# Ones-products behind the states, in the projections' banks, with two reorderings on GpSimd and VectorE

### Which function is being tuned?

```python
proj = hidden_states @ in_proj_w.T
gate, xBC, dt = jnp.split(proj, [INTER, INTER + CONV_DIM], axis=-1)
xBC = silu(causal_conv4(xBC) + conv_b)
x, Bm, Cm = jnp.split(xBC, [INTER, INTER + NG * SS], axis=-1)
# _ssd, by chunk c and head h
scores = jnp.einsum('bclhn,bcshn->bchls', Cc, Bc) * Lmat
Ydiag = jnp.einsum('bchls,bcshp->bclhp', scores, xdt)
states = jnp.einsum('bclhn,bchl,bclhp->bchpn', Bc, decay_states, xdt)
# prev[c + 1] = prev[c] * chunk_decay[c] + states[c]
Yoff = jnp.einsum('bclhn,bchpn,bchl->bclhp', Cc, prev, jnp.exp(cs))
Y = (Ydiag + Yoff).reshape(Bsz, S, H, P) + x * D[None, None, :, None]
# then, by group of 1024 channels
yg = y * jax.nn.silu(gate)
rstd = rsqrt(mean(yg_g ** 2, axis=-1) + EPS)
out = ((yg_g * rstd) * norm_w) @ out_proj_w.T
```

### What was edited?

TensorE's order in c = 2 and 3: the ones-product comes behind the second half of y and the states, directly ahead of the second out-projection; it and the second out-projection of each chunk take banks of the projections' ring (0 to 2) in place of banks 5 to 7. VectorE computes D*x + YD first into `ytmp`, then YO*growth in place, then adds the two; what frees the y banks for TensorE is the second of these (`s_ye`) and no longer the third (`s_yf`, which is gone). In c = 2 and 3 its first half of y stands between the two conv blocks, `mean_square` behind the second half, and `add_out` behind the state. GpSimd makes both low parts of y ahead of the power, and ScalarE both high parts ahead of the remaining conv activations. Hunks that only drop or rename semaphores are left out.

```diff
--- before.py
+++ after.py
...
@@ -212,12 +212,15 @@
         def xp_order():
             order = []
             for t in range(LAST + 1):
+                w = step_units(t)[2]
                 for c in range(NC):
+                    if (t, c) == (LAST, 2):
+                        order += [("T", 0, kt) for kt in range(KT)]
                     order += [s for s in step_slices(t, c) if s[0] != "out"]
-            order += [("T", 0, kt) for kt in range(KT)] + [("A", 0, 0)]
+                    if c >= 2 and w is not None:
+                        order += [("ssq", w, c - 2), ("out", w, O_AT[c][1])]
             for b in range(BATCH):
-                if b:
-                    order.append(("A", b, 0))
+                order.append(("A", b, 0))
                 for o in range(OT):
                     order += [("w1", b, o), ("w3", b, o)]
                     if b == 0 and o == T_MID1:
@@ -236,13 +239,10 @@
                     if v is not None:
                         order += [("gram", v), ("btr", v)] if c == 0 else []
                         order += [("xt", v, c, 0), ("xt", v, c, 1)]
-                    states = [("st", v, c, 0), ("st", v, c, 1)] if v is not None and c + 1 < NC else []
-                    if c < 2:
-                        order += states
-                    elif w is not None:
-                        order += [("out", w, O_AT[c][0]), ("ssq", w, c - 2)] + states + [("out", w, O_AT[c][1])]
-                    else:
-                        order += states
+                    if c >= 2 and w is not None:
+                        order.append(("out", w, O_AT[c][0]))
+                    if v is not None and c + 1 < NC:
+                        order += [("st", v, c, 0), ("st", v, c, 1)]
             return order
 
         M = m_order()
@@ -253,6 +253,10 @@
 
         def m_bank(what):
             return bank[5 + M_AT[what] % MB]
+
+        def out_bank(w, c):
+
+            return m_bank(("out", w, c)) if ("out", w, c) in M_AT else xp_bank(("out", w, c))
 
         def next_chunk(t, c):
 
@@ -443,6 +447,8 @@
                 elif kind == "aux":
                     d = AUX(k)
                     pool.wait_ge(s_lo, n_lo["w3", a, k])
+                    if a == 0 and k == 0:
+                        pool.wait_ge(s_rstd, n_rstd[NU - 1, 1])
                     up = wo_h[32:64, d, 0:AUX_A2]
                     pool.tensor_tensor(up, raw[32:64, n % RAW, 0:AUX_A2], up.bitcast(fp32), ALU.subtract).then_inc(s_aux, 1)
                     pool.wait_ge(s_aux, n_tile[a, k])
@@ -515,9 +521,9 @@
                     if not ring and v is not None and c + 1 < NC:
                         decayed(v, c)
                     if w is not None:
-                        rstd(w, c - 2)
                         y_low(w, z, 0)
                         y_low(w, z, 1)
+                        rstd(w, c - 2)
 
             pool.wait_ge(s_half, 1)
             for s in RING[:2]:
@@ -706,14 +712,13 @@
                     if follows is not None:
                         for q in range(4):
                             clamped(*follows, q)
+                if a is not None:
+                    y_high(w, z, 0)
+                    y_high(w, z, 1)
                 for k in waiting:
                     conv_silu(u, k)
-                if a is not None:
-                    y_high(w, z, 0)
                 if len(ring) <= 4 and follows is not None:
                     decays(*follows)
-                if a is not None:
-                    y_high(w, z, 1)
 
             def token_high(what, kt, src):
                 b = what[1]
@@ -869,20 +874,19 @@
             def y_half(u, c, h):
                 d = group_of(u) % 2
                 dve.wait_ge(s_ymm, n_ymm[u, c, h])
-                flat = YD[:].rearrange("p (k n) -> p k n", k=4)
+                grown = ebc[:, 4 * h:4 * h + 4, :]
+                if c:
+                    dve.wait_ge(s_y, n_y[u, c, h] - 1)
+                for n in range(4):
+                    k = 4 * h + n
+                    x = x_ch[:, u % 3, k, tok(c)]
+                    last = dve.scalar_tensor_tensor(ytmp[:, n, :] if c else x, x, cpar[:, d, PAR_D + k:PAR_D + k + 1], YD[:, tok(n)],
+                                                    op0=ALU.mult, op1=ALU.add)
                 if c:
                     dve.wait_ge(s_e, 32 * ((NC - 1) * u + c))
-                    dve.wait_ge(s_y, n_y[u, c, h] - 1)
-                    dve.tensor_tensor(ytmp[:], YO[:].rearrange("p (k n) -> p k n", k=4), ebc[:, 4 * h:4 * h + 4, :],
-                                      ALU.mult).then_inc(s_ye, 1)
+                    dve.tensor_tensor(grown, YO[:].rearrange("p (k n) -> p k n", k=4), grown, ALU.mult).then_inc(s_ye, 1)
                     dve.wait_ge(s_ye, n_ye[u, c, h])
-                    dve.tensor_tensor(ytmp[:], flat, ytmp[:], ALU.add).then_inc(s_yf, 1)
-                    dve.wait_ge(s_yf, n_yf[u, c, h])
-                    flat = ytmp[:]
-                for n in range(4):
-                    k = 4 * h + n
-                    dst = x_ch[:, u % 3, k, tok(c)]
-                    last = dve.scalar_tensor_tensor(dst, dst, cpar[:, d, PAR_D + k:PAR_D + k + 1], flat[:, n, :], op0=ALU.mult, op1=ALU.add)
+                    last = dve.tensor_tensor(x_ch[:, u % 3, 4 * h:4 * h + 4, tok(c)], ytmp[:], grown, ALU.add)
                 last.then_inc(s_y, 1)
 
             def state(u, c):
@@ -917,7 +921,7 @@
 
             def mean_square(w, s):
                 dve.wait_ge(s_ssq, n_ssq[w, s])
-                src = m_bank(("ssq", w, s))[:, 0:4].rearrange("p (c n) -> p c n", c=2)[:, :, 0]
+                src = xp_bank(("ssq", w, s))[:, 0:4].rearrange("p (c n) -> p c n", c=2)[:, :, 0]
                 dve.tensor_scalar(rst[:, 0, 2 * s:2 * s + 2], src, 1.0 / GC, EPS, ALU.mult, ALU.add).then_inc(s_rs, 1)
 
             def add_out(w, c):
@@ -928,9 +932,9 @@
                     dve.wait_ge(s_scr[b], 48)
                 scale = rst[:, 1, c:c + 1]
                 if g == 0:
-                    dve.tensor_scalar(acc[:, b, c, :], m_bank(("out", w, c))[:], scale, None, ALU.mult).then_inc(s_acc, 1)
+                    dve.tensor_scalar(acc[:, b, c, :], out_bank(w, c)[:], scale, None, ALU.mult).then_inc(s_acc, 1)
                 else:
-                    dve.scalar_tensor_tensor(acc[:, b, c, :], m_bank(("out", w, c))[:], scale, acc[:, b, c, :],
+                    dve.scalar_tensor_tensor(acc[:, b, c, :], out_bank(w, c)[:], scale, acc[:, b, c, :],
                                              op0=ALU.mult, op1=ALU.add).then_inc(s_acc, 1)
 
             def pending(t, c):
@@ -971,18 +975,20 @@
                         taps(u, ring[0][2])
                     if w is not None:
                         reduced(w, O_AT[c][0])
+                    if v is not None:
+                        y_half(v, c, 0)
                     if len(ring) > 1:
                         taps(u, ring[1][2])
-                    if v is not None:
-                        y_half(v, c, 0)
                     if w is not None:
                         reduced(w, O_AT[c][1])
-                        mean_square(w, c - 2)
-                        add_out(w, O_AT[c][0])
                     if v is not None:
                         y_half(v, c, 1)
-                        if c + 1 < NC:
-                            state(v, c)
+                    if w is not None:
+                        mean_square(w, c - 2)
+                    if v is not None and c + 1 < NC:
+                        state(v, c)
+                    if w is not None:
+                        add_out(w, O_AT[c][0])
 
             def stats(what, src):
                 n = NORMS[what] - 1
@@ -1173,6 +1179,10 @@
                     pe.wait_ge(f_lowl, a + 1)
                 elif kind == "w1":
                     pe.wait_ge(f_silu, n_tile[a, k])
+                elif kind == "ssq":
+                    pe.wait_ge(s_rs, n_rs[a, k])
+                elif kind == "out":
+                    pe.wait_ge(s_acc, n_acc[a, k])
                 else:
                     pe.wait_ge(f_g, n_tile[a, k])
 
@@ -1189,8 +1199,6 @@
                     pe.wait_ge(s_xdt, n_xdt[tuple(key)])
                 elif kind == "st":
                     pe.wait_ge(s_st, n_st[tuple(key)])
-                elif kind == "ssq":
-                    pe.wait_ge(s_rs, n_rs[tuple(key)])
                 else:
                     pe.wait_ge(s_acc, n_acc[tuple(key)])
 
@@ -1240,14 +1248,11 @@
                 if (u, c, h) != (0, 0, 0):
                     before = (u, c, 0) if h else (u, c - 1, 1) if c else (u - 1, NC - 1, 1)
                     if before[1]:
-                        pe.wait_ge(s_yf, n_yf[before])
+                        pe.wait_ge(s_ye, n_ye[before])
                     else:
                         pe.wait_ge(s_y, n_y[before])
                 if c:
                     pe.wait_ge(s_st, n_st[u, c - 1, 1])
-                    done = n_ye[u, c, h] - 1
-                    if done:
```

(24 more changed lines are left out.)

### Where does the old version spend its time?

One profiled execution on the slowest core, in us unless ns is written; L12 is line 12 of the kernel. 1 busy time (PEld: TensorE's weight loads), 2 busy tenths in 40 slices (PEclk: granted clock), 3 DMA queues, 4 the chain that ended last, 5 costly groups with the idle time before them and its releaser, 6 DMA issues.

```text
span 2152.1 us, 27982 instructions
## 1 busy us (share of the span) xinstructions
PE 1901.9 (88%) x9936; PEld 1531.5 (71%) x9936; DVE 1453.8 (68%) x2124; ACT 1308.6 (61%) x2532; POOL 824.2 (38%) x632
## 2 busy tenths in 40 slices
PE   5588798989999898989898989898989888799897
PEld 4466677767777787777776777777767766677686
DVE  4477867786768677877778676868786877523212
ACT  4677657575757575767666666666766665323232
POOL 2122425243525252434433433444242523345353
PEclk9799999999999999999999999999999999999998
DMA  3325332342334232524152324332443242113342
GB/s 101 135 86 150 98 118 73 117 121 89 110 97 141 83 116 79 159 71 129 62 153 63 130 69 147 91 110 90 126 106 99 91 134 87 54 59 108 98 118 74
DMA packets 134249, 222.95 MB, mean 104 GB/s; under 512 B 11616, under 2 KB 65632, under 8 KB 125664
## 3 DMA queue, kind: packets, MB, share of 16 engines
q1 hardware_dynamic: 134112, 221.17, 34.1%
HBM read 215.88 MB, written 5.24 MB: 103 GB/s over the span
## 4 chain that ended last, share of the span: by engine, by line
PE 54%; DVE 22%; ACT 10%; issue 8%; DMA 4%; POOL 2%; SPq 0%; ACTq 0%; POOLq 0%; DVEq 0%
PE bank L1199 13%; PE bank L1201 12%; PE bank L1200 12%; PE bank L1259 5%; DVE ssum L916 4%; PE bank L1269 4%; DVE x_ch L822 3%; DMA raw<-w_stream 3%; PE bank L1253 3%; DVE x_ch L885 3%; DVE pm L867 3%; ACT pm L639 2%; PE bank L1236 2%; ACT sw_h L567 1%; DVE ytmp L876 1%
## 5 line engine op out<-in xcount | busy, mean ns | idle before, releaser
L437 POOL TENSOR_TENSOR sw_l<-raw,sw_h 128x512 fp32r<-128x512 f32 x334 | 463.3, 1394 | 871.8 <-ACT sw_h L567 871.6
L1199 PE MATMUL bank<-xT_h,sw_h 128*128 128x512 f32 x1336 | 550.9, 412 | 11.8 <-DVE x_ch L822 7.6
L1201 PE MATMUL bank<-xT_l,sw_h 128*128 128x512 f32 x1336 | 526.4, 394 | 0.0
L1200 PE MATMUL bank<-xT_h,sw_l 128*128 128x512 f32 x1336 | 526.3, 394 | 0.0
L822 DVE SCALAR_TENSOR_TENSOR x_ch<-bank,cpar,x_ch 128x511 f32<-128x511 f32 (+2 forms) x384 | 286.8, 747 | 66.0 <-ACT x_ch L615 57.0
L639 ACT ACTIVATE pm<-pm,gs 128x128 f32<-128x128 f32 x1024 | 321.3, 396 | 0.0
L1199 PEld LDWEIGHTS bank<-xT_h,sw_h 128*128 128x128 f32 x1336 | 255.5, 191 | 77.8 <-issue 17.2
L1200 PEld LDWEIGHTS bank<-xT_h,sw_l 128*128 128x128 f32 x1336 | 255.6, 191 | 56.6 <-issue 7.1
L1201 PEld LDWEIGHTS bank<-xT_l,sw_h 128*128 128x128 f32 x1336 | 254.4, 190 | 55.8
L615 ACT ACTIVATE x_ch<-bank,cpar 128x512 f32<-128x512 f32 x128 | 99.5, 777 | 268.7 <-PE bank L1201 267.8
L1199 PE MATMUL bank<-wo_h,yT_h 128*128 128x512 f32 x600 | 249.0, 415 | 7.7 <-POOL yT_l L473 7.7
(11 more groups left out here) (116 smaller groups left out, 2650.1 us busy)
## 6 DMA issues: line engine op xcount, KB each, us to landing
raw<-w_stream SPq DMA_DIRECT2D x352, 256.0 KB, 3.2
pm<-css SPq DMA_DIRECT2D x64, 1024.0 KB, 4.8
ebc<-ecs SPq DMA_DIRECT2D x96, 256.0 KB, 6.2
raw<-f_stream SPq DMA_DIRECT2D x92, 256.0 KB, 2.8
acc<-x_in SPq DMA_DIRECT2D x8, 256.0 KB, 4.3
gsd<-acc SPq DMA_DIRECT2D x2, 1024.0 KB, 4.4
gs<-gsd SPq DMA_DIRECT2D x16, 128.0 KB, 3.0
x_ch<-x_in SPq DMA_DIRECT2D x8, 256.0 KB, 5.2
```

Source lines behind the costliest of these rows:

```text
L437: pool.tensor_tensor(sw_l[:, d, :], src, sw_h[:, d, :].bitcast(fp32), ALU.subtract).then_inc(s_lo, 1)
L1199: pe.matmul(to, lh, rh, start=first, stop=False)
L1200: pe.matmul(to, ll, rh, start=False, stop=False)
L1201: return pe.matmul(to, lh, rl, start=False, stop=last)
```

### How fast was the old version?

| | before |
|---|---|
| median of 3 runs | 2153.5 us (2153.34 to 2154.23) |
| the profiled execution, its time | 2153.94 us |
| its span in the trace | 2152.1 us |
| mean granted TensorE clock | 0.938 of full speed |
| PE busy | 1901.9 us (88%) |
| DVE busy | 1453.8 us (68%) |
| ACT busy | 1308.6 us (61%) |
| POOL busy | 824.2 us (38%) |
| chain that ended last, shares | PE 54%, DVE 22%, ACT 10%, issue 8%, DMA 4%, POOL 2% |
| costliest groups on DVE | L822 (conv taps) 286.8 us, L867 (scores) 176.3 us, L910 (gates) 120.9 us |

### Faster or slower?

New time over old: 0.9278, so faster.

The changed kernel takes 1999.99 us (median of 4 runs, 1998.01 to 2002.64) against 2153.86 us in the same comparison: ratio 0.9278, 95% interval 0.9253 to 0.9303. The profiled execution took 2002.64 us, its span is 2000.9 us.

The account below looks back on a forecast made before the run. TensorE was taken to be held in the third and fourth chunk by VectorE's second sum of squares: 9 us a step, 135 us over 15 full steps, or 2018 us; about four fifths counted gave 2042 us, range 2008 to 2095.

Parts of the forecast that it names:

- what bounds the stage: Third and fourth chunk of a step: TensorE waits for VectorE's second sum of squares, 106.2 us over 31 waits.
- the sum for one step: Third chunk 5 to 6 us saved, fourth about 3.4 us, waits and lower clock together: 9 us in a step of 109 us.
- the undiscounted sum: Full steps: 9 us saved in each of 15, 135 us in all, or 2018 us.
- the discount of one fifth: Whole saving of 135 us: only about four fifths counted on, for a predicted 2042 us.
- VectorE and ScalarE lagging behind a faster TensorE: Reason for counting four fifths: VectorE (68% busy) and ScalarE stay some microseconds behind TensorE.
- The shared banks coming free later: Reason for counting four fifths: banks now shared with the projections come free later; no separate size given.
- Transfers in the steps that load output weights: Reason for counting four fifths: these steps have their own waits on transfers; no separate size given.
- The way to the other side: Projection banks: projections and turns of x wait for VectorE's accumulates, 5 us twice a step, 2165 us; chance of slower 0.04.

### Why was the prediction wrong?

**The main cause.** The kernel became 154 us faster because TensorE no longer stands before the ones-products until VectorE has the second sum of squares. It waited there 106.2 us before and waits 11.9 us now. With nothing but the ones-product put back ahead of the second half of y and the states, the kernel took 2129.8 us and those waits were 104.2 us again: 130 of the 154 us hang on this position.

**Right: what bounds the stage, and the sum for one step.** The prediction read the waits of 5.4 and 1.9 us in the third and fourth chunk, added what the lower clock costs behind them, and came to 5 to 6 us and 3.4 us, 9 us a step. Measured in two equal steps: 6.4 and 3.1 us, together 9.3 us with the first two chunks included. Over the full steps (182.8 to 1751.0 us before, 182.8 to 1614.1 us after) it is 136.9 us, where the undiscounted sum said 135. That they meet so closely is in part luck: the prediction counted 15 full steps and there are 14, for which 9 us a step makes 126; the steps without output weights saved 8.8 us on average, but those with them 10.7. The prediction also kept a part of the lower clock behind the long wait, and all of it went. Of the 136.9 us, 80.6 us is idle time and 56.3 us is products run faster: the busy time of TensorE fell from 1437.93 to 1381.59 us for the same products.

**Wrong: the discount of one fifth.** The prediction took 135 us and counted on about four fifths (that is 108 us; its 2042 us is 111 below the kernel before), giving three reasons. Measured over the full steps was all of it, 136.9 us, and none of the three shows in the trace.

- VectorE and ScalarE lagging behind a faster TensorE: the first two chunks of a step kept their lengths (24.3 and 26.0 us before, 24.3 and 26.2 us after). VectorE's share of busy time rose only from 68% to 72%, and it still waits 152.0 us in all for ScalarE's gate activations, so it has room, and a lag does not build up from step to step.
- The shared banks coming free later: in the changed kernel there is no row of TensorE waiting for the mean square or an accumulate, and the waits of the projections for the conv taps (7.6 us before) are gone. The experiment says the reverse of the fear: with the second out-product back in its old ring the kernel took 2104.2 us, because it then waits 4.87 us in each third chunk for the first one's accumulate.
- Transfers in the steps that load output weights: the seven such steps took 112.9 to 118.1 us and now take 103.6 to 104.9 us, 8.1 to 14.0 us less each, on average more than the others (some 109 us, now 100 to 101 us). What sets them apart lies in their second chunk (29.9 to 31.0 us before, 29.8 to 30.9 after), which the change does not touch. In four of the seven, the third chunk had been 33.6 us or more, with a further wait of about 1.5 us for the conv taps at its start; that went too. It stayed away when the ones-product alone was put back (all third chunks 31.5 to 32.4 us), so it was not TensorE's order that took it away; no run isolates which other part did.

**Missing: the end of the kernel.** The sum stopped at the full steps, and so put what lies behind them at nothing. There the traces differ by another 14.3 us (401.1 to 386.8 us). The first three chunks of the step that no longer projects a new unit gave 5.0 us (68.7 to 63.7 us), with a granted clock of 1.00 in place of 0.90. This too is TensorE's order: with the ones-product alone put back the same stretch took 68.6 us at 0.90. What is behind them, down to the end of the FFN, gave the other 9.3 us (332.4 to 323.1 us), and this is not TensorE's order, for with the ones-product alone put back it took 322.5 us. In the last step of the kernel before, TensorE waited for a low part of y behind GpSimd's power:

```profile
1883.82 0.47 PE L1199 MATMUL bank<-wo_h,yT_h 128*128 128x512 f32 x1 [2.36 <-POOL yT_l L473]
...
1900.13 0.47 PE L1199 MATMUL bank<-wo_h,yT_h 128*128 128x512 f32 x1 [2.35 <-POOL yT_l L473]
```

The products behind each ran at a lower clock (0.72 granted in the six us that follow). With the low parts ahead of the power both waits are gone, and the stretch of that step with its last out-projections and the first products of the FFN takes 45.2 us in place of 51.9. With only the power put back it takes 51.8 us, with only the ones-product put back 44.1. So these 6.7 us are the new order on GpSimd; the remaining 2.6 of the 9.3 us are not traced to a cause.

**How the miss adds up.** In the two traces the change is worth 151.2 us, some 40 more than the 111 forecast: 24 us is the discount, 14.3 the end, and 2 what the full steps gave beyond 135. Without the discount the prediction would have said 2018 us, and with the end added 2004. The stated range went down to 2008 us, 10 below the undiscounted 2018: far enough for the discount alone, and not for the end on top of it.

**The way to the other side** was that the out-product and ones-product in the projections' banks would make projections wait, ending at 2165 us. It did not happen: no row shows such a wait. A slower kernel was near, though, at another place: with GpSimd's power put back ahead of the low parts, and all the rest of the change kept, the kernel took 2188.1 us, 1.7% slower than before. The mean square comes later in the new order, so whatever stands behind it on GpSimd comes later too. The parts of the change that were put back singly are one piece: TensorE's order costs 130 us, GpSimd's 188, the bank of the second out-product 104, VectorE's first half of y 46 and ScalarE's high parts 45. These sum to far more than 154, so they are conditions of one gain and not shares of it. Not put back singly, and so of unknown worth, are the new order of VectorE's arithmetic in a half of y, with the earlier release of the y banks that comes of it (the transfers that refill the growth factors now wait for the end of a half in return), and the later places of the mean square and the accumulate.

### What carries over to other kernels?

When an engine waits for one late result and has independent work behind the wait, put that work in front of it, and then follow the late item down every other engine's queue: whatever stood behind its consumers there (here a power ahead of a low part, an accumulate that frees a bank) has to move as well, or the wait returns elsewhere. Price such a move by the idle time plus the slower products behind it, read from the same products before and after the wait. Discount the sum only for a wait that a row shows to be close behind, and carry it to the end of the kernel: a general doubt about engines that are 60 to 70% busy cost this prediction 24 us, and leaving out the last steps 14.

### What did the runs show of the hardware?

The clock's part was larger than a glance at idle time suggests: 56.3 of the 136.9 us saved in the full steps is busy time. In the kernel before, a third chunk with its 5.4 us wait was granted 0.89 and a fourth with its 1.9 us wait 0.94, both a mixture of the levels 1.2 and 2.4 GHz; the changed kernel's are at 1.00. The eight products with the state, 1.05 us long at the full clock, took 2.05 us behind 5.41 us of wait, 1.61 us behind 2.77 us, 1.16 us behind 0.55 us, and behind 1.92 us in the kernel before:

```profile
958.90 1.65 PE L1253 MATMUL bank<-c_ch,st 128*128 128x128 f32 x8
```

In these runs the clock of a chunk did not follow the sum of its waits. With ScalarE's high parts put back, TensorE stood idle for 2.36 us in the third chunk, in waits of 0.55, 0.78 and 0.92 us, and the chunk was granted 1.00. In the fourth chunk of the kernel before it stood idle for only 1.91 us, but in one wait, and the chunk was granted 0.94; with VectorE's first half of y put back it was 2.76 us in one wait in the third chunk, and 0.94 again. The kernel with ScalarE's high parts put back and the one with VectorE's half put back both took about 2045 us; their mean clocks were 0.974 and 0.961, against 0.976 for the changed kernel.

The Trainium skill says on its page "TensorE: Matmul & The Clock Gate", in the section "HAM oscillation — how this bites in real kernels", that a wait which recurs in every tile makes the engine start cold every time, so that the cost of the transition is paid once per tile. The waits of its example are for a DMA and about 3 to 5 us long. The traces agree in that the cost was paid twice in each step, about 2.3 and 1.7 us by the busy time of the chunks; the second came behind a wait of 1.9 us, shorter than those of the example.
